# One-hot node matrix kept in edge order, its TensorE weights read with a step of eight elements

## The chip, the cores and the metric

One core of one Trainium2 chip runs one kernel. The metric is the device time of one execution in microseconds; a kernel's time is the median of several runs. Engines are named as in the profile: PE is TensorE's matmul, PEld its weight load, DVE is VectorE, ACT is ScalarE, POOL is GpSimd, SP issues DMAs.

## What is computed

A graph attention layer over 6250 nodes and 100000 edges sorted by target node, and then a mixture of experts on the nodes. Only the attention is touched:

```python
q = (xn @ Wq + bq).reshape(n, H, DH)
k = (xn @ Wk + bk).reshape(n, H, DH)
v = (xn @ Wv + bv).reshape(n, H, DH)
ep = ef @ We + be
scores = jnp.einsum('ehd,ehd->eh', q[dst], k[src] + ep[:, None, :]) * scale
scores = scores * ew[:, None]
m = jax.ops.segment_max(scores, dst, num_segments=n)
ex = jnp.exp(scores - m[dst])
s = jax.ops.segment_sum(ex, dst, num_segments=n)
attn = ex / s[dst]
out = jax.ops.segment_sum(attn[:, :, None] * v[src], dst, num_segments=n)
out = out.reshape(n, D) @ Wo + bo
```

Here D = 256, H = 8 heads, all of it in float32.

## The kernel before

The kernel has four stages: projections of all nodes to q, k and v (to about 215 us), the edges (to about 1390 us), the dense layers on the nodes, and the experts.

**The edge stage.** The edges go in 102 chunks of 1024 (EC), two chunks (u = 0 and 1) to a pair, 51 pairs in all. A chunk's edges lie on the 128 partitions, CH = 8 consecutive edges to a partition: edge 8p + j is row j of partition p. All target nodes of a chunk lie in a window of 128 nodes. POOL gathers the rows of k and v of each edge's source (L756, eight gathers a chunk) into `kv`, a slice of `arena`. The rows of q are not gathered: the window's 128 rows of q are loaded (`q_win`), and PE spreads them to the edges with a one-hot matrix, `queries` (L1097): for each j, weights of 128 nodes by the 128 edges 8p + j, times `q_win`, into two PSUM regions of four j each. A float32 matmul stands in the profile as two weight loads and two matmuls, so the eight matmuls of a chunk are 16 instructions of each kind; after each four j the semaphore `q_ps` goes up.

**Where the one-hot matrix comes from.** `hot_nodes` on ACT makes it in two instructions. L885 writes `far_n`, the distance of each edge's target from each node of the window, [128 nodes, 1024 edges] in bfloat16. L888 turns it into ones and zeros in float32, `hot_n`, a slice of `hots`. `far_n` is in edge order (p outside, j inside); L888 reads it with j outside, so the 128 edges that one matmul takes lie side by side in `hot_n` and eight elements apart in `far_n`. A second one-hot matrix, `hot_e` (L895, L899), has edges on the partitions and serves the sums per node (`node_sums`, L1130).

**The order of the work.** Each engine's list is written out by hand in its `slot(k, r, i)`, run by `pair_slots` in a loop over three pairs at a time; one slot finishes pair k - 1 while it begins pair k. On PE a slot is: `across` (L1113, the maxima turned), `queries(k, 0)`, `across_cuts` (L1105), `back` (L1120), `edge_keys(k, 1)` (L1087), `queries(k, 1)`, `features` (L1079), `node_sums` of pair k - 1 with u = 0, `edge_keys`, `features`, `node_sums` with u = 1. On DVE: `add_edge_keys` (L1521), `chunk_maxima` (L1553, L1554), `prepare_pair`, `multiply` (L1530, keys times queries, one instruction for each four j, each waiting for `q_ps`), `less_maxima` (L1562, L1564), `scores` (L1534), `weigh_values` (L1569), and again for u = 1, with `weigh` and `group_maxima` (L1540, L1546, L1547) at the end. On ACT: `cuts`, `hot_edges(k - 1, 0)`, `across_cuts`, `hot_nodes(k + 1, 0)`, `exps(k - 1)` (L903, L906), `hot_edges(k - 1, 1)`, `features`, `hot_nodes(k + 1, 1)`, `sums`. `hot_n` has two buffers, one for each u, and is written a slot ahead of its use. SP loads the next `dst_row` when `hot_n_rdy` says that L888 is done.

Two weight loads that exist already read with a step: in `across`, `Mm[:, j:XC:CH]` is 16 columns, eight float32 elements apart; in `across_cuts`, `cutc[:, f, :]` is 16 columns side by side.

Of the kernel before, what the change touches and what calls it, by code (L numbers as in the profile page):

```python
# [5 lines left out]
N, D, H, ED, FF = 6250, 256, 8, 64, 1024  # L6
# [29 lines left out]
CH = 8  # L36
EC = CH * P
# [43 lines left out]
def gnn_moe_program(nc, x, src, dst, ef, ew, Wq, bq, Wk, bk, Wv, bv, We, be, Wo, bo, g1, b1n, g2, b2n,  # L81
                    W1, b1, W2, b2, alpha, beta, gm, bm, Wr, br, M1, mb1, M2, mb2, out):
    f32, i32, i16, bf16 = mybir.dt.float32, mybir.dt.int32, mybir.dt.int16, mybir.dt.bfloat16
    ALU, ACT, AX = mybir.AluOpType, mybir.ActivationFunctionType, mybir.AxisListType
# [10 lines left out]
    with ExitStack() as ctx:  # L95
        def sb(name, shape, dt=f32):
            return ctx.enter_context(nc.sbuf_tensor(name, shape, dt))
# [95 lines left out]
        far_n = sb("far_n", [P, EC], bf16)  # L193
        far_e = sb("far_e", [P, EC], bf16)
        q_win = sb("q_win", [P, 2, D])
# [14 lines left out]
        assert 2 * XW <= EC  # L210

        hots = sb("hots", [P, 4 * EC])
        hot_n = [hots[:, u * EC:(u + 1) * EC].rearrange("n (j p) -> n j p", j=CH) for u in range(2)]
        hot_e = [hots[:, (2 + u) * EC:(3 + u) * EC].rearrange("p (j n) -> p j n", j=CH) for u in range(2)]
        attn_T, x1_T, x3_T = (across_of(hots, j) for j in range(3))
        x1_nd = tiles_of(hots, 3)
# [66 lines left out]
        def bank(b, n=1):  # L283
            return ps[:, b * 512:(b + n) * 512]

        EF_BANK, EP_BANK, Q_BANK, MAX_BANK, SEG_BANK = 0, 1, 2, 6, 7
# [138 lines left out]
        def tiles_in(g):  # L425
            return NT if g < NG - 2 else (TILES - (NG - 2) * NT) // 2
# [10 lines left out]
        def pair_slots(engine, slot):  # L437
            for k in range(RING):
                slot(k, k, 0)
            with engine.Fori(1, PAIRS // RING - 1) as i:  # L440
                for r in range(RING):
                    slot(i * RING + r, r, i)
            for k in range(PAIRS - RING, PAIRS + 1):
                slot(k, k % RING, k // RING)

        def runs(k):
            return not (isinstance(k, int) and (k < 0 or k >= PAIRS))

        def wait(engine, of, count):
            if not (isinstance(count, int) and count <= 0):  # L450
                engine.wait_ge(of, count)
# [350 lines left out]
        def _(act):  # L802
# [54 lines left out]
            with act.Else():  # L857
# [22 lines left out]
                def hot_nodes(k, u, r):  # L880
                    c = 2 * k + u
                    act.wait_ge(rel_rdy, k + 1)
                    act.wait_ge(drow_ld[u], 16 * (k + 1))
                    wait(act, hot_n_rdy, c)
                    nc.scalar.activation(far_n[:, :], dst_row[:, u, :], ACT.Abs, bias=nfc[:, r, 2 + u:3 + u]).then_inc(far_done, 1)  # L885
                    wait(act, q_ps, 2 * (c - 2) + 2)
                    act.wait_ge(far_done, c + 1)
                    nc.scalar.activation(hot_n[u], far_n[:, :].rearrange("n (p j) -> n j p", j=CH), ACT.Relu,  # L888
                                         bias=ones[:, 0:1], scale=-1.0).then_inc(hot_n_rdy, 1)

                def hot_edges(k, u, r):
# [23 lines left out]
                for u in range(2):  # L915
                    features(0, u)
                    hot_nodes(0, u, 0)
# [74 lines left out]
        def _(pe):  # L992
# [10 lines left out]
            for c0, c1 in ((0, 512), (512, 3 * D)):  # L1003
                for k in range(2):
                    last = nc.tensor.matmul(ps[:, 2 * 512 + c0:2 * 512 + c1], shift_cols[:, k, :], wqkv[:, k, c0:c1], start=k == 0, stop=k == 1)
# [23 lines left out]
            for f in range(3):  # L1029
                last = nc.tensor.matmul(bank(7)[0:1, f * P:f * P + NCH], first[:, f:f + 1], ident[0:NCH, 0:NCH], start=True, stop=True)  # L1030
# [11 lines left out]
            for c in range(GC):  # L1042
                for k in range(2):
                    last = nc.tensor.matmul(bank(7)[:, P + c:P + c + 1], w1[:, k, c * P:(c + 1) * P], ln2[:, 1, k:k + 1], start=k == 0, stop=k == 1)
# [25 lines left out]
            with pe.Else():  # L1070

                def features(k, u):
                    c = 2 * k + u
                    pe.wait_ge(ef_ld[u], 16 * (k + 1))
                    wait(pe, efT_rdy, c)
                    if u == 0:
                        wait(pe, cut2_rdy, k)
                    for j in range(CH // 2):
                        last = nc.tensor.transpose(bank(EF_BANK)[:, j * P:(j + 1) * P], efb[:, u, j * P:(j + 1) * P], ident[:, :])  # L1079
                    last.then_inc(efT_ps, 1)  # L1080

                def edge_keys(k, u):
                    c = 2 * k + u
                    pe.wait_ge(efT_rdy, c + 1)
                    wait(pe, k_added, c)
                    for j in range(CH // 2):
                        last = nc.tensor.matmul(bank(EP_BANK)[:, (u * CH + 2 * j) * DH:(u * CH + 2 * j + 2) * DH], efT[:, u, j * P:(j + 1) * P], weblk[:, :], start=True, stop=True)  # L1087
                    last.then_inc(ep_ps, 1)

                def queries(k, u):  # L1090
                    c = 2 * k + u
                    pe.wait_ge(hot_n_rdy, c + 1)
                    pe.wait_ge(qwin_ld[u], 16 * (k + 1))
                    for n in range(2):
                        wait(pe, q_used, 2 * c + n - 1)
                        for j in range(CH // 2):
                            last = nc.tensor.matmul(bank(Q_BANK + 2 * n, 2)[:, j * D:(j + 1) * D], hot_n[u][:, n * (CH // 2) + j, :], q_win[:, u, :], start=True, stop=True)  # L1097
                        last.then_inc(q_ps, 1)

                def across_cuts(k):  # L1100
                    pe.wait_ge(cut_rdy, k + 1)
                    pe.wait_ge(efT_rdy, 2 * k + 2)
                    pe.nop(nofuse=True)
                    for f in range(2):
                        last = nc.tensor.transpose(bank(EF_BANK)[0:2 * H, f * P:(f + 1) * P], cutc[:, f, :], ident[:, :])  # L1105
                    last.then_inc(ct_ps, 1)

                def across(k):
                    pe.wait_ge(group_max, k + 1)
                    pe.nop(nofuse=True)  # L1110
                    ends = bank(MAX_BANK)[0:2 * H, 0:2 * P].rearrange("q (p f) -> q f p", f=2)
                    for f, j in enumerate((0, CH - 1)):
                        last = nc.tensor.transpose(ends[:, f, :], Mm[:, j:XC:CH], ident[:, :])  # L1113
                    last.then_inc(mt_ps, 1)

                def back(k):
                    pe.wait_ge(chunk_max, k + 1)
                    pe.nop(nofuse=True)
                    for f in range(2):
                        last = nc.tensor.transpose(bank(MAX_BANK)[:, 2 * P + f * 2 * H:2 * P + (f + 1) * 2 * H], G2[:, f:2 * P:2], ident[0:2 * H, 0:2 * H])  # L1120
                    last.then_inc(bt_ps, 1)

                def node_sums(k, u, r):
                    c = 2 * k + u
                    pe.wait_ge(exp_done, c + 1)
                    pe.wait_ge(pv_done, c + 1)
                    pe.wait_ge(hot_e_rdy, c + 1)
                    wait(pe, osb_rdy, c)
                    for j in range(CH):
                        last = nc.tensor.matmul(bank(SEG_BANK)[:, 0:ACC], hot_e[u][:, j, :], kv[2 * r + u][:, j, 0:ACC], start=j == 0, stop=j == CH - 1)  # L1130
                    last.then_inc(seg_ps, 1)

                for u in range(2):
                    features(0, u)
                edge_keys(0, 0)

                def slot(k, r, i):
                    before = (r - 1) % RING
                    if runs(k - 1):
                        across(k - 1)  # L1140
                    if runs(k):
                        queries(k, 0)
                        across_cuts(k)
                    if runs(k - 1):
                        back(k - 1)
                    if runs(k):
                        edge_keys(k, 1)
                        queries(k, 1)
                    if runs(k + 1):
                        features(k + 1, 0)  # L1150
                    if runs(k - 1):
                        node_sums(k - 1, 0, before)
                    if runs(k + 1):
                        edge_keys(k + 1, 0)
                        features(k + 1, 1)
                    if runs(k - 1):
                        node_sums(k - 1, 1, before)

                pair_slots(pe, slot)
# [62 lines left out]
            for g in range(NG):  # L1222
                n = tiles_in(g)
# [649 lines left out]
```

## Time and profile before

| | |
|---|---|
| median of 3 runs | 2333.81 us (2333.72 to 2338.61) |
| the profiled execution, its own time | 2335.23 us |
| its span in the trace | 2333.6 us |
| busy share of the span: PE, PEld, DVE, ACT, POOL | 86%, 70%, 75%, 48%, 49% |
| mean granted clock of TensorE | 0.948 of full |
| L888 | 102 instructions, 222.2 us |
| L1097, matmuls | 1632 instructions, 393.7 us |
| L1097, weight loads | 1632 instructions, 314.1 us |

A group of instructions is read as line, engine, operation, written tile <- read tiles, and how many; then the busy time, the mean duration, and the time that the engine stood idle just before them with what ended it. Matmuls are pipelined and their durations overlap, so the pace of a row of matmuls is read from the time that the whole row takes, less the last one, over the number of steps between. The profiled execution took 1.6 us more than its span and is 0.06% above the median.

### The profile page before, as it was taken

The page shows a single profiled execution, that of the slowest core. Times are in us where ns is not written, and L with a number is a line of the kernel's source. Part 1 is how long each engine was busy: PE and PEld are TensorE (multiplying, and loading weights), DVE is VectorE, ACT ScalarE, POOL GpSimd, SP SyncE. Part 2 cuts the span into 40 slices and gives each one's busy share as a digit, 9 for nine tenths or more (in the row PEclk, how much of TensorE's full clock was granted, in tenths as well). Part 3 has the DMA queues.
Part 4 walks back from the last instruction along what each step waited for, and adds up shares of the span by engine and source line. Part 5 has one row for each costly group of instructions (what it writes and reads, how often), then busy time and mean ns, then how long its engine had stood idle before and what let it go on. Part 6 is the DMA issues. An engine that isn't in the chain of part 4 may idle for free.

```text
span 2333.6 us, 35763 instructions
## 1 busy us (share of the span) xinstructions
PE 2013.3 (86%) x9433; PEld 1628.5 (70%) x9433; DVE 1746.4 (75%) x3123; ACT 1112.8 (48%) x2116; POOL 1150.8 (49%) x1128
## 2 busy tenths in 40 slices
PE   4887788888888888888888869999999769999994
PEld 2555677677776677767676757777777658888883
DVE  5774899999999999999999974666666634444442
ACT  0001677767677777777777742222222123333331
POOL 1112776767666676666766700233333424444442
PEclk8998899999999999999999999999999879999997
DMA  5655888888888888888888821333332234444445
GB/s 176 231 187 192 288 284 263 258 259 262 257 265 253 266 263 256 259 260 263 257 260 262 259 84 57 101 119 127 106 101 86 89 95 74 73 74 73 73 72 139
DMA packets 243491, 427.18 MB, mean 183 GB/s; under 512 B 45183, under 2 KB 151576, under 8 KB 243017
## 3 DMA queue, kind: packets, MB, share of 16 engines
q0 software_dynamic: 86656, 242.19, 36.8%
q1 hardware_dynamic: 154392, 176.87, 24.2%
q10 hardware_dynamic: 2353, 7.04, 0.8%
q8 instruction: 41, 0.67, 0.1%
q14 instruction: 49, 0.40, 0.1%
HBM read 346.04 MB, written 86.34 MB: 185 GB/s over the span
## 4 chain that ended last, share of the span: by engine, by line
PE 47%; DVE 31%; issue 16%; POOL 2%; DMA 1%; DVEq 1%; ACT 0%; POOLq 0%; SPq 0%
PE ps L1268 8%; PE ps L1278 8%; PE ps L1097 8%; DVE arena L1530 7%; PE ps L1209 7%; DVE S L1534 7%; PE ps L1191 7%; DVE arena L1569 6%; DVE arena L1521 5%; PE ps L1176 2%; DVE Mm L1562 2%; PE ps L996 1%; PE ps L1258 1%; DVE Fm L1546 1%; PE ps L1204 1%
## 5 line engine op out<-in xcount | busy, mean ns | idle before, releaser
L756 POOL DMA_INDIRECT arena<-kv_rows,epk x816 | 786.6, 964 | 360.7 <-issue 242.0
L1130 PE MATMUL ps<-arena,hots 128*128 128x264 f32 x1632 | 421.9, 416 | 110.4 <-issue 105.0
L1130 PEld LDWEIGHTS ps<-arena,hots 128*128 128x128 f32 x1632 | 327.2, 206 | 181.9 <-issue 123.4
L1097 PE MATMUL ps<-q_win,hots 128*128 128x256 f32 x1632 | 393.7, 396 | 0.4 <-DVE arena L1530 0.4
L1097 PEld LDWEIGHTS ps<-q_win,hots 128*128 128x128 f32 x1632 | 314.1, 197 | 49.7 <-issue 3.9
L797 POOL DMA_INDIRECT sum_rows<-arena,to_node x112 | 191.8, 1713 | 248.0 <-DVE arena L1833 197.5
L716 POOL TENSOR_TENSOR rs<-ve,half 128x3 f32<-128x3 f32 (+3 forms) x60 | 54.1, 901 | 447.7 <-DVE ve L1642 278.9
L895 ACT ACTIVATE far_e<-iota,negrel 128x128 bf16<-128x128 f32 x816 | 248.8, 389 | 0.0
L1521 DVE TENSOR_TENSOR arena<-arena,ps 128x2048 f32<-128x2048 f32 x102 | 232.0, 2274 | 20.3 <-DMA arena<-kv_rows,epk 17.8
L1530 DVE TENSOR_TENSOR arena<-arena,ps 128x1024 f32<-128x1024 f32 x204 | 240.3, 1216 | 5.9 <-PE ps L1097 5.8
L986 ACT ACTIVATE arena<-ps,b_st 128x256 f32<-128x256 f32 x224 | 106.0, 473 | 272.4 <-PE ps L1268 272.4
L1534 DVE TENSOR_REDUCE S<-arena 128x64 f32<-128x2048 f32 x102 | 233.0, 2284 | 1.8
L1569 DVE TENSOR_TENSOR arena<-arena,ps 128x2048 f32<-128x2048 f32 x102 | 232.4, 2279 | 0.3 <-ACT ps L903 0.3
L888 ACT ACTIVATE hots<-far_n,ones 128x1024 f32<-128x1024 bf16 x102 | 222.2, 2179 | 3.9
L1268 PE MATMUL ps<-arena,hots 128*128 128x256 f32 x896 | 205.5, 383 | 1.3 <-ACT arena L978 1.3
L1278 PE MATMUL ps<-hots,arena 128*128 128x256 f32 x896 | 202.5, 379 | 0.0
L1268 PEld LDWEIGHTS ps<-arena,hots 128*128 128x128 f32 x896 | 172.0, 192 | 25.8 <-ACT arena L978 2.0
L1191 PE MATMUL ps<-hots,w 128*128 128x384 f32 (+1 forms) x544 | 179.9, 480 | 0.9 <-ACT hots L948 0.9
L1278 PEld LDWEIGHTS ps<-hots,arena 128*128 128x128 f32 x896 | 166.1, 190 | 20.3
L1829 DVE TENSOR_TENSOR arena<-ps,arena 128x512 f32<-128x512 f32 x56 | 38.7, 691 | 188.8 <-PE ps L1278 188.8
L1209 PE MATMUL ps<-w,arena 128*128 128x256 f32 x784 | 176.0, 381 | 0.0
L1209 PEld LDWEIGHTS ps<-w,arena 128*128 128x128 f32 x784 | 146.5, 190 | 18.5
(213 smaller groups left out, 2613.2 us busy)
## 6 DMA issues: line engine op xcount, KB each, us to landing
efb<-in_edge_attr SPq DMA_DIRECT2D x102, 256.0 KB, 4.7
dst_row<-dst SPq DMA_DIRECT2D x102, 256.0 KB, 4.6
arena<-xs_rows SPq DMA_DIRECT2D x56, 260.0 KB, 3.3
acc_rows<-osb SPq DMA_DIRECT2D x102, 132.0 KB
arena<-kv_rows,epk POOLq DMA_INDIRECT x816, 4.5
q_win<-q_rows SPq DMA_DIRECT2D x102, 128.0 KB, 3.6
kv_rows<-early SPq DMA_DIRECT2D x49, 256.0 KB, 2.3
arena<-in_L_ffn_W SPq DMA_DIRECT2D x16, 512.0 KB, 4.5
```

The source lines that it names most:

```text
L756: pool.indirect_dma_start(kv[2 * r + u][:, j, :], None, kv_rows[:, :], bass.IndirectOffsetOnAxis(ap=epk[:, r, u, j, 0:1].bitcast(i32), axi ...
L895: ins = nc.scalar.activation(far_e[:, j * P:(j + 1) * P], iota[:, :], ACT.Abs, bias=negrel[:, r, u, j:j + 1])
L1097: last = nc.tensor.matmul(bank(Q_BANK + 2 * n, 2)[:, j * D:(j + 1) * D], hot_n[u][:, n * (CH // 2) + j, :], q_win[:, u, :], start=True, st ...
L1130: last = nc.tensor.matmul(bank(SEG_BANK)[:, 0:ACC], hot_e[u][:, j, :], kv[2 * r + u][:, j, 0:ACC], start=j == 0, stop=j == CH - 1)
L1191: last = nc.tensor.matmul(bank(4 + c % 2)[:, 0:n * P], w1[:, k, c * P:(c + 1) * P], x1_T[:, k, 0:n * P], start=k == 0, stop=k == 1)
L1209: last = nc.tensor.matmul(bank(6, 2)[:, t * D:(t + 1) * D], hid_nd[:, c, t * P:(t + 1) * P], w2[:, c, :], start=c == 0, stop=c == GC - 1)
L1268: last = nc.tensor.matmul(bank(c)[:, 0:MT], m1_st[i % 2][:, k, c * P:(c + 1) * P], xs_T[i % 2][:, k, :], start=k == 0, stop=k == 1)
L1278: last = nc.tensor.matmul(bank(5 + i % 2)[:, t * D:(t + 1) * D], hid[i % 2][:, c, t * P:(t + 1) * P], m2_st[i % 2][:, c, :], start=c == 0, ...
L1521: nc.vector.tensor_tensor(keys, keys, bank(EP_BANK)[:, u * CH * DH:(u + 1) * CH * DH].rearrange("p (j d) -> p j d", j=CH).unsqueeze(2) .to ...
L1530: nc.vector.tensor_tensor(keys, keys, bank(Q_BANK + 2 * n, 2).rearrange("p (j n) -> p j n", j=CH // 2), ALU.mult).then_inc(q_used, 1)
L1534: pairs.step(nc.vector.tensor_reduce(S[:, r, u * CH * H:(u + 1) * CH * H].rearrange("p (h j) -> p j h", h=H), kv[2 * r + u][:, :, D:2 * D] ...
L1569: nc.vector.tensor_tensor(values, values, weight_ps[:, u, :, :].unsqueeze(3).to_broadcast([P, CH, H, DH]), ALU.mult).then_inc(pv_done, 1)
```

## The change

`hot_n` is written in the order of `far_n`: L888 reads and writes 1024 elements side by side. The matmuls of `queries` take their weights from it as 128 elements, eight float32 elements (32 bytes) apart. The number and order of instructions on every engine stay, as do sizes, buffers and semaphores; no line number moves.

```diff
@@ -210,7 +210,7 @@
         hots = sb("hots", [P, 4 * EC])
-        hot_n = [hots[:, u * EC:(u + 1) * EC].rearrange("n (j p) -> n j p", j=CH) for u in range(2)]
+        hot_n = [hots[:, u * EC:(u + 1) * EC] for u in range(2)]
@@ -885,7 +885,7 @@
                     act.wait_ge(far_done, c + 1)
-                    nc.scalar.activation(hot_n[u], far_n[:, :].rearrange("n (p j) -> n j p", j=CH), ACT.Relu,
+                    nc.scalar.activation(hot_n[u], far_n[:, :], ACT.Relu,
                                          bias=ones[:, 0:1], scale=-1.0).then_inc(hot_n_rdy, 1)
@@ -1094,7 +1094,7 @@
                         for j in range(CH // 2):
-                            last = nc.tensor.matmul(bank(Q_BANK + 2 * n, 2)[:, j * D:(j + 1) * D], hot_n[u][:, n * (CH // 2) + j, :], q_win[:, u, :], start=True, stop=True)
+                            last = nc.tensor.matmul(bank(Q_BANK + 2 * n, 2)[:, j * D:(j + 1) * D], hot_n[u][:, n * (CH // 2) + j:EC:CH], q_win[:, u, :], start=True, stop=True)
                         last.then_inc(q_ps, 1)
```

## Rows read from the trace of the kernel before

**Rows 1.** Busy time by stretch, the steady part of the edges; columns in its head

```profile
core 0: us, PE busy (x) PEld busy (x) DVE busy (x) ACT busy (x) POOL busy (x), PEclk, DMA share, GB/s
260.00:1350.00 1090.00, 929.56 (x4566) 770.74 (x4565) 1048.56 (x968) 804.12 (x1554) 754.62 (x783) 0.96 0.85 262
```

**Rows 2.** What DVE waited for, 250 to 1390 us: total us, times, longest

```profile
DVE Fm L1546 <- DVE S L1540: 8.7, 51, 0.2
DVE arena L1530 <- PE ps L1097: 5.8, 8, 0.9
DVE arena L1521 <- DMA arena<-kv_rows,epk: 2.3, 1, 2.3
...
DVE arena L1569 <- ACT ps L903: 0.3, 1, 0.3
```

**Rows 3.** Groups of ACT: busy us, mean ns | idle before, releaser

```profile
L888 ACT ACTIVATE hots<-far_n,ones 128x1024 f32<-128x1024 bf16 x102 | 222.2, 2179 | 3.9
L899 ACT ACTIVATE hots<-far_e,ones 128x1024 f32<-128x1024 bf16 x102 | 117.2, 1149 | 6.0 <-ACT far_e L895 0.4
```

**Rows 4.** Timeline of one pair: start us, us, instruction, [idle before]; x16 merged

```profile
927.51 3.71 PE L1097 MATMUL ps<-q_win,hots 128*128 128x256 f32 x16
...
931.37 0.41 PE L1120 MATMUL ps<-ident,G 16*128 16x16 f32 x2
...
932.65 3.67 PE L1097 MATMUL ps<-q_win,hots 128*128 128x256 f32 x16
...
938.92 5.49 PE L1130 MATMUL ps<-arena,hots 128*128 128x264 f32 x16 [2.16 <-issue]
```

**Rows 5.** The same pair, DVE and ACT

```profile
930.88 2.35 DVE L1530 TENSOR_TENSOR arena<-arena,ps 128x1024 f32<-128x1024 f32 x2
...
932.93 2.20 ACT L888 ACTIVATE hots<-far_n,ones 128x1024 f32<-128x1024 bf16 x1
...
933.15 0.88 DVE L1562 COPY_PREDICATED Mm<-epk,ps 128x128 f32<-128x128 int32 x2
934.14 0.29 DVE L1564 TENSOR_TENSOR S<-S,Mm 128x128 f32<-128x128 f32 x1
...
934.35 2.28 DVE L1534 TENSOR_REDUCE S<-arena 128x64 f32<-128x2048 f32 x1
935.02 0.27 ACT L903 ACTIVATE ps<-S 128x128 f32<-128x128 f32 x1
...
936.54 2.27 DVE L1569 TENSOR_TENSOR arena<-arena,ps 128x2048 f32<-128x2048 f32 x1
```

**Rows 6.** The instructions of L1097, L1113 and L1105: ns min/median/max

```profile
L1097 PEld LDWEIGHTS ps<-q_win,hots x1632: 186/190/337, 229.7 to 1361.9; 128*128 128x128 f32 x182
...
L1113 PEld LDWEIGHTS ps<-ident,Mm x102: 91/92/96, 250.8 to 1375.5; 128*16 128x16 f32 x102
...
L1105 PEld LDWEIGHTS ps<-ident,cutc x102: 89/90/91, 234.4 to 1357.2; 128*16 128x16 f32 x102
```

**Rows 7.** Timeline, weight loads in a row without a long matmul between

```profile
931.71 0.97 PEld L1087 LDWEIGHTS ps<-weblk,efT 128*128 128x128 f32 x8
...
949.49 0.12 PEld L1113 LDWEIGHTS ps<-ident,Mm 128*16 128x16 f32 x2 [0.66 <-issue]
```

**Rows 8.** Timeline, the first pair

```profile
226.53 2.13 ACT L888 ACTIVATE hots<-far_n,ones 128x1024 f32<-128x1024 bf16 x1
...
229.76 5.04 PE L1097 MATMUL ps<-q_win,hots 128*128 128x256 f32 x16
...
232.31 2.29 DVE L1521 TENSOR_TENSOR arena<-arena,ps 128x2048 f32<-128x2048 f32 x1 [12.93 <-DMA arena<-kv_rows,epk]
...
234.86 2.35 DVE L1530 TENSOR_TENSOR arena<-arena,ps 128x1024 f32<-128x1024 f32 x2
```

## The prediction, made before the changed kernel ran

> **What bounds the kernel now.** I read first the busy times of the steady part of the edge stage, since both touched instructions lie there and nowhere else. Of 1090 us DVE is busy 1048.6, PE 929.6, ACT 804.1 [rows 1]: DVE works 96% of the time, PE stands still 15%, ACT 26%. DVE is the bound. Next I read what DVE waited for, because only those waits can be given back: over the whole stage 5.8 us for the queries of PE (8 times of 51 pairs), 2.3 us for a gather, 0.3 us for ACT; the largest item, 8.7 us in 51 equal pieces, is the gap between two instructions of its own that depend on each other [rows 2]. The reader is to see two things. ACT, which the change relieves, held DVE up for 0.3 us. PE, whose weight loads the change makes harder, is the one other engine that DVE waits for at all, and how near it is has to be measured.
>
> That measure is in the timeline of one pair. The 16 matmuls of queries(k, 0) end at 927.51 + 3.71 = 931.22 us [rows 4]. The two halves of L1530 take 2.35 us from 930.88 on [rows 5], so the second, which needs the last of those matmuls, starts halfway at about 932.05: a slack of 0.8 us. L1120 follows queries(k, 0) on PE and ends at 931.78; its reader L1562 starts at 933.15: a slack of 1.4 us. queries(k, 1) is not wanted by DVE for many microseconds, and behind it PE stands idle 2.16 us before L1130 [rows 4], which starts when L1569 ends, at 936.54 + 2.27 = 938.81. So a slower queries(k, 0) is free up to 0.8 us in most pairs; in the 8 pairs where L1530 already waits every nanosecond is paid.
>
> **What is removed: the step in L888.** L888 takes 2179 ns, and L899, the same operation on the same shape and types read side by side, takes 1149 ns [rows 3]. I take 1149 for the new L888: 102 x 1.03 = 105 us less of ACT. On the path that is worth nothing. L888 writes a slot ahead of its use, so queries do not wait for it. What stands behind it in ACT's queue is the exponential L903, at 935.02, for an input that L1564 finishes at 934.43 [rows 5]: it will start some 0.6 us earlier, but its reader L1569 stands behind L1534 on DVE until 936.63 and cannot use that. Next behind come L899 and the copies, whose readers on PE wait for DVE in that place. In the first pair L888 does stand before the first queries (226.53, then 229.76), but DVE there waits 12.93 us for the gathers and is in L1521 until 234.60, and its first L1530 starts at 234.86 [rows 8]: 1 us earlier queries can give that one row 0.26 us at the most. SP's next load of dst_row moves forward by 1 us into a queue that nobody waits for. Sum of the gain: 0, at most this 0.26 and the 0.3 us of rows 2.
>
> **What is added: a step of 32 bytes in 1632 weight loads.** What counts is not how long a load lasts but how fast loads can follow each other, against the matmul that covers them. The matmuls of L1097 follow each other every (3.67 - 0.38)/15 = 0.219 us [rows 4]. A row of loads with only short matmuls between, L1087, runs at (0.97 - 0.19)/7 = 0.111 us a load [rows 7]. So a load may become 0.105 us longer, nearly double, before it shows at all, and it may grow by 0.8/16 = 0.05 us more before an ordinary pair lets DVE wait. The point of decision is a load every 0.27 us, 2.4 times the present pace.
>
> The trace holds no load of 128 columns with this step; it does hold one of 16 columns with exactly this step, L1113, beside one of 16 columns without, L1105. Their durations are 92 and 90 ns [rows 6]. That is 2 ns on 16 columns, 16 ns on 128: a load every 0.127 us, hidden wholly. This is the lower bound, and the cost is 0. From above there are two rows. The first is ACT's: the step of 16 bytes in L888 costs (2179 - 1149)/1024 = 1.006 ns an element. The same on 128 columns is 129 ns, a load every 0.240 us, 0.021 over the matmul's 0.219: 0.34 us in each row of 16. Paid in the 8 pairs without slack that is 2.7 us, and with the last pair, where both queries lie on the chain, some 3.5 us. The second is that two loads of L1113 together take 0.12 us, so the second started 0.028 us after the first [rows 7]; if that was all needed for 16 columns, 128 need 0.224 us, and with 5 ns of rounding 0.264. That last value is 0.045 over the cover, 0.72 us a row, still inside the slack: 8 x 0.72 = 5.8 us, 7 with the last pair. Below nothing there is no mechanism in the load itself: its cover does not shrink, and a hidden load cannot give time back.
>
> I take the lower value, 0, because L1113 is the only row of this engine, of this type and of this step; a doubled cost per column (0.8 ns more on each of 16) would have made it 13 ns longer than L1105, and it is 2. Even if I am wrong by the price of ACT, the result is 3.5 us, less than the 0.2% (4.7 us) which is about what a measurement of this kernel can tell from no change.
>
> A rule of the Trainium skill speaks against the change here: "SBUF — State Buffer", in "Door 1: The DMA port swizzle", says that SBUF is read in lines of 16 bytes, that a step is free only while accesses share a line (up to 4 float32), and that each access to a new line pays. The trace agrees for ACT, with L888 at 2179 against 1149 ns; for TensorE L1113 with 92 against 90 ns does not show it. The page gives no price.
>
> **Sum.** Against the profiled execution: 2335.2 - 0 (ACT) + 0 (loads) = 2335.2; that execution was 1.4 us above the median, so for the median 2333.8, with 2337 at ACT's price and 2341 at the upper bound of L1113.
>
> **Rivals.**
> *The step costs TensorE more than ACT, and slower is the result.* L888's step is 16 bytes and made it 2179/1149 = 1.9 times as long [rows 3]; the new step is 32 bytes. If each doubling of the bytes costs that factor again, the load goes from 0.111 us to 0.111 x 1.9 x 1.9 = 0.40 us, 0.18 over its cover, and each row of 16 takes 2.9 us more. The second L1530 of every pair then waits 2.9 - 0.8 = 2.1 us, 51 x 2.1 = 107 us; and PE has 5.8 us more a pair against 15% of a pair's 1140/51 = 22.4 us, 3.3 us, of idle time, so by PE's own work it is 51 x 2.5 = 128 us. Time: 2441 to 2462. For it speaks that the slowdown of L888 is real and that PE is what DVE waits for; against it L1113: at 0.40 us for 128 columns its 16 would need 50 ns, and its second load started after 28 [rows 7]. It decides from 0.27 us a load on; below that it is nothing. The rule of the Trainium skill above would make a penalty of some size certain, since the new step leaves the line at every element. Chance 0.10.
> *The loads cost ACT's price or up to 0.264 us.* The mechanism above, 2337 to 2341. Chance 0.19.
> *The ACT time does come back.* If the earlier start of ACT's later work moved PE's rows so that the 8 waits for L1097 and the one for a gather vanish, 5.8 + 2.3 = 8.1 us would go: 2325.7. Those waits are not ended by ACT in rows 2, so I see no way but a shift of phases; half of it, 2329.7, is more likely than all. Chance 0.07.
> *The change does not do what it says:* L888 stays at 2.2 us because something else than its step made it slow. L899 speaks against it, and the time would be 2333.8 all the same, so it is inside the forecast.
>
> **How the numbers follow.** The forecast, nothing on the path, has 0.64; with the 0.19 of the dearer loads, 0.10 of the load of 0.40 us and 0.07 of a gain that makes 1. Faster by over 0.2% (below 2329.1): 0.05, most of the gain case. Slower by over 0.2% (above 2338.5): 0.10 for the load of 0.40 us, 0.07 for the upper part of the dearer loads, 0.03 for the spread of the runs, whose highest was 2338.61: 0.20. Within: 0.75. The range goes from 2328, half of the possible gain and the spread, to 2342, the upper bound of L1113 and the spread; it leaves out the load of 0.40 us and the far end of the gain.
>
> **What the profile after would show.** L888 near 1149 ns and ACT's busy time near 1008 us instead of 1112.8. The weight loads of L1097: near 206 ns if I am right, near 320 at ACT's price, above 350 if the rival holds. The rows of 16 matmuls still at 3.7 us in the first case, 4.0 to 4.4 in the second, 6.6 in the third. DVE's wait for L1097 still near 5.8 us in 8 pieces; 51 pieces would show the rival. L903 some 0.6 us earlier with no change in when L1569 starts. Wrong would I be if a load lasts no longer than its cover but the matmuls still slow down, for instance because the matmul's own reading suffers from the load's.

## The result: slower by half a per cent

The changed kernel took 2347.28 us (median of 4, 2346.56 to 2351.58) beside 2334.78 us for the kernel before (2333.72 to 2338.61): 1.0055 of it, 95% interval 1.0039 to 1.0071. The forecast was 2333.8 and its range ended at 2342. The profiled execution took 2347.38 us, its span is 2345.7, 12.1 more than before. Rows of the page of the changed kernel, as line, engine, operation and count, busy us and mean ns, idle us just before with its releaser:

```profile
span 2345.7 us, 35763 instructions
...
PE 2033.7 (87%) x9433; PEld 1694.4 (72%) x9433; DVE 1746.4 (74%) x3123; ACT 1013.9 (43%) x2116; POOL 1155.2 (49%) x1128
...
L1097 PE MATMUL ps<-q_win,hots 128*128 128x256 f32 x1632 | 451.5, 434 | 0.4 <-DVE arena L1530 0.4
L1130 PE MATMUL ps<-arena,hots 128*128 128x264 f32 x1632 | 386.8, 391 | 65.6 <-issue 60.3
L1097 PEld LDWEIGHTS ps<-q_win,hots 128*128 128x128 f32 x1632 | 412.6, 335 | 19.8 <-issue 3.6
...
L1530 DVE TENSOR_TENSOR arena<-arena,ps 128x1024 f32<-128x1024 f32 x204 | 241.1, 1216 | 17.6 <-PE ps L1097 17.5
```

What DVE waited for, 250 to 1400 us (total us, times, longest), answering [rows 2]:

```profile
DVE arena L1530 <- PE ps L1097: 17.5, 18, 1.1
DVE Fm L1546 <- DVE S L1540: 8.6, 50, 0.2
DVE arena L1521 <- DMA arena<-kv_rows,epk: 3.2, 1, 3.2
...
DVE arena L1569 <- ACT ps L903: 0.3, 1, 0.3
```

The instructions of L888 and the weight loads of L1097, ns min/median/max, answering [rows 3, 6]:

```profile
L888 ACT ACTIVATE hots<-far_n,ones x102: 1147/1149/1152, 224.8 to 1355.1; 128x1024 f32<-128x1024 bf16 x102
...
L1097 PEld LDWEIGHTS ps<-q_win,hots x1632: 312/336/343, 228.3 to 1373.6; 128*128 128x128 f32 x182
```

Three things are to be seen. L888 did fall to 1149 ns, ACT is 98.9 us less busy, and DVE got nothing of it. DVE's own busy time is the same to 0.1 us; its wait for L1097 went from 5.8 us in 8 pieces to 17.5 us in 18 pieces, and these 11.7 us are nearly the whole loss of 12.1 us in the span. And L1130, which the change does not touch, became faster, from a mean of 416 to 391 ns, while L1097 became slower by more than its loads ask. The last is the clue. The timeline of PE in the changed kernel, the steady case first and then a pair that stalls:

```profile
593.19 0.38 PE L1113 MATMUL ps<-ident,Mm 128*16 128x128 f32 x2 [1.93 <-DVE Mm L1547]
593.41 4.20 PE L1097 MATMUL ps<-q_win,hots 128*128 128x256 f32 x16
...
599.04 4.14 PE L1097 MATMUL ps<-q_win,hots 128*128 128x256 f32 x16
...
604.82 3.80 PE L1130 MATMUL ps<-arena,hots 128*128 128x264 f32 x16 [1.20 <-issue]
...
615.39 0.38 PE L1113 MATMUL ps<-ident,Mm 128*16 128x128 f32 x2 [1.93 <-DVE Mm L1547]
615.60 5.65 PE L1097 MATMUL ps<-q_win,hots 128*128 128x256 f32 x16
```

Two rows of the kernel before stand beside them: a row of 16 that stalled DVE there too, and L1113 in the slot that follows the L1130 of 5.49 us [rows 4]:

```profile
477.27 5.40 PE L1097 MATMUL ps<-q_win,hots 128*128 128x256 f32 x16
...
949.52 0.38 PE L1113 MATMUL ps<-ident,Mm 128*16 128x128 f32 x2 [0.27 <-DVE Mm L1547]
```

A row of 16 takes 4.14 to 4.20 us where it took 3.67 to 3.71 [rows 4]: 0.47 to 0.49 us more. By the starts of its matmuls in the trace, they follow each other every 0.240 us in place of 0.216, which makes 14 x 0.024 = 0.34 us; another 0.13 us lies between the first and the second (0.440 in place of 0.315), where no matmul of the row covers the slower load yet. That alone leaves 0.3 us of the slack of 0.8. But the row at 615.60 takes 5.65 us, and its like before the change took 5.40, only 0.25 us less. The granted clock says why; below, before and after, the same stretches of a pair with their busy times and PEclk, the third number from the right (DMA share and GB/s stand behind it). The kernel before, L1130 at 938.90 and queries(k, 0) at 477.30:

```profile
938.90:944.40 5.50, 5.48 (x18) 4.42 (x19) 5.50 (x4) 3.93 (x4) 2.91 (x4) 0.69 0.96 330
477.30:482.60 5.30, 5.30 (x19) 4.25 (x18) 4.44 (x6) 3.70 (x11) 4.11 (x4) 0.68 0.77 219
```

The changed kernel, L1130 at 604.80 and queries(k, 0) at 615.60:

```profile
604.80:608.60 3.80, 3.78 (x18) 3.28 (x19) 3.80 (x2) 2.35 (x3) 2.89 (x4) 1.00 0.96 319
615.60:621.20 5.60, 5.60 (x20) 4.78 (x18) 4.47 (x6) 3.74 (x11) 4.21 (x5) 0.70 0.72 233
```

In each slot PE stands idle twice: before L1130 of u = 0 (2.16 us before, 1.20 after in these pairs) and before L1113 (1.93 us in both). In some slots the granted clock falls for a stretch to half, 1.2 GHz, about where one of these idle times ends. After the first it falls over L1130, which DVE does not wait for; after the second it falls over queries(k, 0), the one row with little slack. Counted in the trace's record of the granted clock, by those that begin between 250 and 1390 us, the kernel before has 30 such stretches in 51 pairs, 8 of them over queries(k, 0); the changed one has 18, and 17 of them lie there. All 8 waits of DVE before, and all 18 after, fall into pairs with such a stretch over queries(k, 0) (one pair after has two). The reading is that the longer rows of L1097 fill the first idle time, and so the clock falls less often, but in the costly place. A stretch over L1130 also makes L1130 longer and so takes from the second idle time, 0.27 us in place of 1.93 at 949.52; whether that shields the queries behind it was not tested.

### The profile page after: what moved, and what is told of

Same layout as the page of the kernel before. It is cut to its first block, busy times and chain, and to the rows that moved or that the text cites. A ratio compares the mean times of both kernels' runs of the same rounds, so it can differ in the third digit from the quotient of the medians.

```text
span 2345.7 us, 35763 instructions
## 1 busy us (share of the span) xinstructions
PE 2033.7 (87%) x9433; PEld 1694.4 (72%) x9433; DVE 1746.4 (74%) x3123; ACT 1013.9 (43%) x2116; POOL 1155.2 (49%) x1128
## 4 chain that ended last, share of the span: by engine, by line
PE 44%; DVE 29%; issue 21%; POOL 2%; DMA 1%; DVEq 1%; ACT 0%; POOLq 0%; SPq 0%
PE ps L1268 8%; PE ps L1278 8%; PE ps L1209 7%; PE ps L1191 7%; PE ps L1097 6%; DVE S L1534 6%; DVE arena L1530 6%; DVE arena L1569 6%; DVE arena L1521 5%; PE ps L1176 2%; DVE Mm L1562 2%; PE ps L996 1%; PE ps L1258 1%; DVE Fm L1546 1%; PE ps L1204 1%
## 5 line engine op out<-in xcount | busy, mean ns | idle before, releaser
L1097 PE MATMUL ps<-q_win,hots 128*128 128x256 f32 x1632 | 451.5, 434 | 0.4 <-DVE arena L1530 0.4
L1130 PE MATMUL ps<-arena,hots 128*128 128x264 f32 x1632 | 386.8, 391 | 65.6 <-issue 60.3
L1097 PEld LDWEIGHTS ps<-q_win,hots 128*128 128x128 f32 x1632 | 412.6, 335 | 19.8 <-issue 3.6
L1130 PEld LDWEIGHTS ps<-arena,hots 128*128 128x128 f32 x1632 | 303.9, 191 | 124.2 <-issue 77.0
L1530 DVE TENSOR_TENSOR arena<-arena,ps 128x1024 f32<-128x1024 f32 x204 | 241.1, 1216 | 17.6 <-PE ps L1097 17.5
L1268 PEld LDWEIGHTS ps<-arena,hots 128*128 128x128 f32 x896 | 172.2, 192 | 25.9 <-ACT arena L978 2.0
L1021 PE MATMUL ps<-early,norms 128*128 128x512 f32 (+1 forms) x392 | 135.7, 503 | 19.0 <-ACT norms L826 16.9
```

The source lines that it names most:

```text
L1268: last = nc.tensor.matmul(bank(c)[:, 0:MT], m1_st[i % 2][:, k, c * P:(c + 1) * P], xs_T[i % 2][:, k, :], start=k == 0, stop=k == 1)
L1530: nc.vector.tensor_tensor(keys, keys, bank(Q_BANK + 2 * n, 2).rearrange("p (j n) -> p j n", j=CH // 2), ALU.mult).then_inc(q_used, 1)
```

## The experiments

The theory, formed from the two traces: (a) a load every 0.24 us lengthens each row of 16 by 0.47 us, which in itself is inside the slack; (b) it also shortens PE's idle time before L1130, so that the low stretches of the clock move to queries(k, 0); (c) DVE pays for each of them, and 0.2 us more than before because of (a). Rivals: the earlier end of L888 moved the work; or the longer loads cost DVE directly.

### The two halves of the change apart

First the changed kernel with its matmuls reading their weights side by side, so that only L888 is new:

```diff
-    last = nc.tensor.matmul(..., hot_n[u][:, n * (CH // 2) + j:EC:CH], q_win[:, u, :], start=True, stop=True)
+    last = nc.tensor.matmul(..., hot_n[u][:, (n * (CH // 2) + j) * P:(n * (CH // 2) + j + 1) * P], q_win[:, u, :], start=True, stop=True)
```

> L888 reads and writes side by side, as in the changed kernel, but the matmuls of L1097 take 128 elements side by side as weights, as before. The queries are therefore spread to the edges in another order than the reference's; no instruction is left out. Theory (the load's step is the cause): the rows of 16 matmuls stay at 3.7 us, DVE waits for L1097 some 6 us in 8 pieces, and the time is that of the kernel before, 2333 to 2338 us. Rival (the earlier end of L888 moves ACT's later work and with it PE's idle time and the low stretches of its clock): DVE's wait for L1097 rises to 12 us or more and the time is 2340 or above, with no change in the loads.

Measured: 2334.29 us beside 2335.45, ratio 0.9991 (0.9982 to 1.0000). DVE waited for L1097 6 times:

```profile
DVE arena L1530 <- PE ps L1097: 4.5, 6, 0.9
```

The faster L888 gives at most 0.2% and costs nothing. That rival is out. Then the changed kernel with the step put back into L888, so that only the weight loads are new:

```diff
-    nc.scalar.activation(hot_n[u], far_n[:, :], ACT.Relu,
+    nc.scalar.activation(hot_n[u].rearrange("n (j p) -> n j p", j=CH), far_n[:, :].rearrange("n (p j) -> n j p", j=CH), ACT.Relu,
```

> The weights of L1097 are read eight elements apart, as in the changed kernel, and L888 reads with its step and takes 2.2 us, as before. The queries are spread to the edges in another order than the reference's; no instruction is left out. Theory (the load's step is the cause): a load every 0.240 us in place of the matmul's 0.216, DVE's wait for L1097 at 15 to 19 us, the time 2344 to 2349 us. Rival (ACT is needed for it): DVE's wait stays below 10 us and the time below 2340.

Measured: 2348.04 us beside 2335.45, ratio 1.0048 (1.0034 to 1.0061), and

```profile
DVE arena L1530 <- PE ps L1097: 18.4, 22, 1.1
```

The step in the weight loads makes the whole loss, without any help from ACT.

### Work in PE's idle time

Six more float32 matmuls, whose result nobody reads, at one of the two idle times. Into the changed kernel, before L1113:

```diff
+                def filler(count, b):
+                    for _ in range(count):
+                        nc.tensor.matmul(bank(b)[:, 0:P], ident[:, :], ident[:, :], start=True, stop=True)
...
                         node_sums(k - 1, 1, before)
+                    if runs(k + 1) and runs(k - 1):
+                        wait(pe, q_used, 4 * k + 3)
+                        filler(6, Q_BANK)
```

> The changed kernel, with six further float32 matmuls of 128 x 128 by 128 at the end of each of PE's slots, in the 1.9 us in which PE waits for the maxima before L1113; their result is read by nobody. Theory (a low stretch of TensorE's clock falls on queries(k, 0) after this idle time and is what DVE pays for; the load every 0.240 us alone stays inside the slack of 0.8 us): the low stretches over L1097 go, DVE's wait for L1097 falls from 17.5 us to below 4, and the time is 2329 to 2336 us. Rival (the longer loads cost DVE directly, whatever the clock): the wait stays at 12 us or more, and the time stays at 2343 to 2350, or rises if the added matmuls are in the way.

Measured: 2329.20 us beside 2335.45, ratio 0.9972 (0.9960 to 0.9983). DVE's list of waits has no entry for L1097 left:

```profile
DVE Fm L1553 <- DVE S L1547: 8.7, 51, 0.2
DVE arena L1528 <- DMA arena<-kv_rows,epk: 2.7, 1, 2.7
DVE arena L1528 <- issue: 2.7, 14, 0.2
DVE G L1560 <- PE ps L1113: 0.7, 1, 0.7
```

The steady part, 260 to 1350 us, has a granted clock of 1.00 where it had 0.96 [rows 1] (the last three numbers are the clock, the DMA share and GB/s):

```profile
260.00:1350.00 1090.00, 996.53 (x5175) 898.90 (x5173) 1053.66 (x975) 712.62 (x1565) 758.98 (x784) 1.00 0.83 262
```

PE has more work, each load of L1097 is as slow as in the changed kernel (a median of 336 ns), and the time is 18 us lower. DVE pays nothing for the slower loads as long as the clock stays up over them.

The kernel before, with the same filling in the same place:

> The kernel before, with the same six further matmuls before L1113 whose result nobody reads; no load has a step. Theory (once no low stretch of the clock falls on queries(k, 0), a load every 0.240 us fits into the slack of 0.8 us and costs nothing): DVE's wait for L1097 near 0, the time 2327 to 2331 us, within 2 us of the changed kernel with the same filling. Rival (the step has a direct price of its own, whatever the clock): this kernel is 5 us or more below the changed kernel with the filling, 2324 or less.

Measured: 2330.05 us beside 2333.87, ratio 0.9982 (0.9973 to 0.9991); DVE waits for L1097 once, 0.3 us. With and without the step the filled kernels lie within 1 us (2329.20 and 2330.05), or 0.9972 and 0.9982 of the kernel before as it ran beside each, with overlapping intervals. It also shows that the low stretches do no harm where DVE does not wait: 24 are left here, none over queries(k, 0), and L1130 runs at a mean of 419 ns.

The opposite, in the kernel before: the six matmuls before L1130, in the idle time of 2.2 us, and no step anywhere.

```diff
+                        wait(pe, osb_rdy, 2 * (k - 1))
+                        filler(6, SEG_BANK)
                         node_sums(k - 1, 0, before)
```

> The kernel before, with six further float32 matmuls of 128 x 128 by 128 in the other idle time of PE's slot, the 2.2 us before the first node_sums (L1130); their result is read by nobody. No load has a step. Theory (before the change the clock mostly fell after this idle time, over L1130, where it is free; if PE is busy there it falls after the idle time before L1113 and so over queries(k, 0)): fewer low stretches over L1130, more over L1097, DVE's wait for L1097 from 5.8 us to 10 to 15, the time 2338 to 2345 us, so that the kernel before gets slower without any slower load. Rival (the step of the loads is all of it): DVE's wait stays near 6 us and the time at 2333 to 2337.

Measured: 2339.62 us beside 2335.45, ratio 1.0023 (1.0014 to 1.0032). The profiled execution was the fastest of its 11, 2336.69 us; in it

```profile
DVE arena L1536 <- PE ps L1097: 9.0, 13, 0.8
```

and the group of L1130 in its list of lines:

```profile
L1130 PE MATMUL ps<-arena,hots 128*128 128x264 f32 x1632 | 384.7, 389 | 38.0 <-issue 35.2 <-DVE arena L1575 0.6 <-ACT osb L913 0.6
```

So the kernel before gets slower by matmuls that stand in idle time and do not fill it up (0.82 us are left before the L1130 at 941.79), and it shows the same signature as the change: L1130 down from 416 to 389 ns, the waits for L1097 from 8 to 13 pieces. Of 14 low stretches none lies over L1130 any more and 12 lie over queries(k, 0). The size in this one profile, 9.0 us, is just below what was expected, and its span is only 1.4 us above that of the kernel before; the median lies inside the expected range. This is the run that shows (b) apart from any slow load.

Three matmuls in place of six in the changed kernel, before L1113:

> The changed kernel with three further matmuls before L1113 in place of six, so that some 1.2 us of the idle time of 1.9 us stay. Theory (the clock falls over queries(k, 0) because of how long PE stood idle just before): part of the low stretches come back, DVE's wait for L1097 between 3 and 14 us, the time 2332 to 2343. Rival (any work in that gap is enough, for instance because it only must be cut in two): the wait below 2 us and the time 2328 to 2331, as with six.

Measured: 2327.45 us beside 2337.46, ratio 0.9963 (0.9949 to 0.9976), no wait for L1097 left in the edge stage, mean clock 1.00 from 260 to 1350 us. The timeline shows how little work was added:

```profile
648.20 3.73 PE L1130 MATMUL ps<-arena,hots 128*128 128x264 f32 x16
651.76 0.83 PE L1135 MATMUL ps<-ident 128*128 128x128 f32 x6
653.86 0.38 PE L1113 MATMUL ps<-ident,Mm 128*16 128x128 f32 x2 [1.26 <-DVE Mm L1554]
```

My expectation missed: 1.26 us of idle time are left, and no low stretch came back over queries(k, 0). Two are left in all, one over L1130 at 265 us and one at the very end of the stage. The rival, that any work in the gap is enough, agrees with this run. The kernel has the lowest median of this study, below both the kernel before and the changed one; its interval overlaps that of the six matmuls, so three are not shown to be better than six.

### The step in one chunk of each pair

The change for one u alone, once for 0 and once for 1:

```diff
+                    if u == 0:
+                        hot, far = hots[:, u * EC:(u + 1) * EC], far_n[:, :]
+                    else:
+                        hot, far = hot_n[u], far_n[:, :].rearrange("n (p j) -> n j p", j=CH)
+                    nc.scalar.activation(hot, far, ACT.Relu, bias=ones[:, 0:1], scale=-1.0).then_inc(hot_n_rdy, 1)
...
+                            weights = hots[:, u * EC + at:(u + 1) * EC:CH] if u == 0 else hot_n[u][:, at, :]
```

> The change for the second chunk of each pair only: queries(k, 1), which DVE wants 7 us later, read with the step; queries(k, 0) and their L888 are as before. Theory: no slack of DVE is touched, but the idle time before L1130 shrinks by 0.38 us, so that somewhat more of the low stretches of the clock fall on queries(k, 0): DVE's wait for L1097 at 6 to 10 us in pieces no longer than 0.9 us, the time 2335 to 2340. Rival (loads that take longer than their cover cost only where DVE waits for them): the wait at 6 us and the time that of the kernel before.

Measured: 2342.34 us beside 2333.87, ratio 1.0033 (1.0022 to 1.0044). No row that DVE waits for has a slow load here, and still (its L1102 is queries, its L1535 multiply)

```profile
DVE arena L1535 <- PE ps L1102: 11.3, 17, 0.8
```

No piece is longer than before, 11.3/17 = 0.66 us each, but there are 17. The direction is as expected; the wait and the time are both above the expected ranges.

> The change for the first chunk of each pair only: queries(k, 0), which have the slack of 0.8 us, read with the step; queries(k, 1) and their L888 are as before. Theory: each row of 16 of u = 0 takes 0.38 us longer and each stall of DVE grows by as much, and the idle time before L1130 shrinks by half of what it does with both. DVE's wait for L1097 at 11 to 16 us, the time 2340 to 2345. A reading by which all of the price is the placing of the clock's low stretches would give the same time as for the second chunk alone.

Measured: 2349.82 us beside 2333.87, ratio 1.0064 (1.0051 to 1.0078), and

```profile
DVE arena L1535 <- PE ps L1102: 20.1, 21, 1.2
```

A miss: I expected a wait of 11 to 16 us and a time of 2340 to 2345. Each piece is 0.96 us, as with the whole change, but there are 21. The two halves also differ in the way in which the theory wants it: with the step in queries(k, 0) the longest piece is 1.2 us, without it 0.8, so the slower loads do add to each stall once there is one, and the placing of the low stretches is not all of the price. That half of the change costs as much as all of it shows that the number of low stretches over queries(k, 0) does not follow simply from the length of one idle time.

The same count in every trace, one profiled execution each:

| kernel | low stretches | over queries(k, 0) | DVE's waits for them |
|---|---|---|---|
| before | 30 | 8 | 8, 5.8 us |
| changed | 18 | 17 | 18, 17.5 us |
| L888 side by side only | 29 | 6 | 6, 4.5 us |
| step in the loads only | 19 | 19 | 22, 18.4 us |
| changed, six matmuls before L1113 | 1 | 0 | 0 |
| changed, three matmuls before L1113 | 2 | 0 | 0 |
| before, six matmuls before L1113 | 24 | 0 | 1, 0.3 us |
| before, six matmuls before L1130 | 14 | 12 | 13, 9.0 us |
| step for u = 0 only | 26 | 20 | 21, 20.1 us |
| step for u = 1 only | 21 | 15 | 17, 11.3 us |

Except for the single 0.3 us, every wait lies in a pair with a low stretch over queries(k, 0); a pair can have two waits, one for each half of L1530.

### What a step costs a weight load

Rows of 16 loads, step by step, covered only by matmuls of 8 columns, between rows of ordinary matmuls:

```diff
+            for _ in range(8):
+                nc.tensor.matmul(probe[:, 0:8], w2_flat[:, 0:1*P:1], ident[:, 0:8], start=True, stop=True)
+            for _ in range(4):
+                nc.tensor.matmul(probe, ident[:, :], w2[:, 0, :], start=True, stop=True)
...
+            for _ in range(8):
+                nc.tensor.matmul(probe[:, 0:8], w2_flat[:, 0:16*P:16], ident[:, 0:8], start=True, stop=True)
```

> The kernel before, with rows of 16 weight loads of 128 float32 columns with a step of 1, 2, 3, 4, 5, 6, 8, 12 and 16 elements, each row with matmuls of 8 columns as its only cover, in the idle time of PE ahead of the edges; their results are read by nobody. The time is some 50 us longer for them. Theory (a step is free while neighbours share a line of 16 bytes, and each access to a new line costs the same whatever the distance): a load every 0.11 us for 1 and 2 elements, 0.24 us for 4, 5, 6, 8, 12 and 16, and 3 in between. Rival (the price grows with the distance): 0.24 us at 8 and more at 12 and 16, less at 4.

Measured, the rows of loads in the timeline, with steps of 1, 2, 3, 4, 5, 6, 8, 12 and 16 elements in this order:

```profile
232.40 1.97 PEld L1053 LDWEIGHTS ps<-ident,w 128*128 128x128 f32 x16
...
235.91 2.06 PEld L1057 LDWEIGHTS ps<-ident,w 128*128 128x128 f32 x16
...
239.52 2.92 PEld L1061 LDWEIGHTS ps<-ident,w 128*128 128x128 f32 x16
...
245.52 3.85 PEld L1065 LDWEIGHTS ps<-ident,w 128*128 128x128 f32 x16
...
252.45 3.61 PEld L1069 LDWEIGHTS ps<-ident,w 128*128 128x128 f32 x16
...
259.14 3.70 PEld L1073 LDWEIGHTS ps<-ident,w 128*128 128x128 f32 x16
...
265.92 3.96 PEld L1077 LDWEIGHTS ps<-ident,w 128*128 128x128 f32 x16
...
272.96 4.34 PEld L1081 LDWEIGHTS ps<-ident,w 128*128 128x128 f32 x16
...
280.38 3.78 PEld L1085 LDWEIGHTS ps<-ident,w 128*128 128x128 f32 x16
```

Less the last load and over 15 steps this is a load every 0.12 us at a step of 1 and 2, 0.18 at 3, and 0.22 to 0.24 at 4, 5, 6 and 8, 0.26 at 12; the row with 16 elements, 0.23, ran with a granted clock of 0.50, so it does not compare. The price is complete at 4 elements and does not grow from there to 8; at 12 it is a little higher than the theory says, and at 16 it stays open. The Trainium skill, "SBUF — State Buffer", "Door 1: The DMA port swizzle", calls a step of up to 4 float32 free. For TensorE's weight loads this run shows 4 elements at the full price of 8, and only 2 as free.

## Why the prediction was wrong, step by step

**What bounds the kernel.** Right. DVE is the bound, only its waits can move the time, and 11.7 of the 12.1 us of loss in the span are in the wait that I had named as the near one, L1530 for L1097.

**ACT's 105 us are worth nothing.** Right: 98.9 us less busy time, L888 at 1149 ns, and with that half alone 0.9991 of the time.

**The load's pace.** I had three values, 0.127 us from L1113's duration, 0.240 from ACT's price for a step, 0.264 from the spacing of L1113's two loads. I took the first, and put 0 into the sum. The one that I put aside was right: 0.24. The signs that I had listed for it came, too: rows of 16 at 4.14 to 4.20 us, inside 4.0 to 4.4. ACT's price per element, 1.0 ns, carried over to TensorE exactly enough, (0.242 - 0.119)/128 = 0.96 ns in the probe, and the spacing bound held too. The error was to read L1113's duration: 2 ns more on 16 columns say nothing on the pace, though on 128 columns the duration rose too, from a median of 190 to 336 ns. Where three rows speak on a price and two agree, the third should not have been taken because it is nearest in kind.

**What the pace costs.** This is the step that failed, more than the pace itself. The sum had 0 for the loads, at ACT's price I had written 3.5 us, and it was 12.5. The row of 16 grew by 0.47 us, not 0.34, because its first load has no cover (0.13 us), which I had left out; even so it stayed inside the slack of 0.8. But I took "the 8 pairs without slack" as fixed. They were not 8 pairs by nature; they were the pairs in which the clock had fallen over queries(k, 0), after PE's own idle time. I never looked at what made them stall. Nor is "every nanosecond" of the 0.34 us paid there: a stalled row grew by 0.25 us, from 5.40 to 5.65, because at the low clock the matmuls go every 0.427 us and hide the load. By pieces: 8 of 5.8/8 = 0.73 us became 18 of 0.97. The number makes 10 x 0.73 = 7.3 us, the size 18 x 0.25 = 4.5, together, but for rounding, the 11.7 that DVE lost.

**Idle time on PE as cover.** I used the 2.16 us before L1130 as a place in which the longer queries(k, 1) vanish. They did, and that was part of the damage: the step for that chunk alone costs 0.33%.

**The rivals.** The load of 0.40 us did not come. Dearer loads inside the slack were the true case, with the wrong price. A shift of phases was in my list only as a gain; it came as a loss, and by PE's idle time, not by ACT. That the filled kernels lie at 2327.45 to 2330.05, near the 2329.7 that I had put for half of the gain, confirms nothing of it: they lose DVE's waits for L1097 by added matmuls.

**What stays open.** Why three small matmuls are enough to keep the clock up, and why the step for the first chunk alone (2349.82 us) costs no less than the whole change, was not settled. That the low stretches over L1097 carry the loss is shown by filling either idle time; the rule by which they fall was not sought, so their number in a new kernel can't be forecast from this.

## What to carry to other kernels

Where one engine waits for TensorE with less than a microsecond to spare, ask for every stall which clock TensorE had and where it stood idle before: idle time there is not free cover, since filling one gap can move the low clock onto the row that matters. A weight load of 128 float32 columns with a step of four to twelve elements went at half its pace (0.22 to 0.26 us in place of 0.12); under matmuls of 256 float32 columns a step of eight made a row of 16 13% longer (4.14 us in place of 3.67), and taking the step out of ACT to put it there is worth nothing unless ACT is waited for. Three small matmuls in the gap before the critical row took the changed kernel from 0.5% above the old one to 0.4% below it. That gain is not the change's: six of them made the kernel before 0.2% faster as well, and three were not tried there.

## What the hardware did that I had not expected

In the changed kernel the granted clock fell over queries(k, 0) after idle times of no more than 1.93 us, and with 0.83 us of work in that gap, six instructions, it no longer fell there in any pair. Rows of loads with a step of 3 to 12 elements, covered by matmuls of 8 columns, were each followed by a low stretch although the engine was busy all the time; the first line is such a row, the second the ordinary matmuls behind it (clock third from the right):

```profile
245.50:249.00 3.50, 3.50 (x17) 3.48 (x15) 0.00 (x0) 0.00 (x0) 2.75 (x3) 0.98 0.71 226
249.30:252.40 3.10, 3.10 (x8) 2.53 (x9) 0.00 (x0) 0.00 (x0) 2.41 (x3) 0.50 0.67 210
```

The duration of a 16-column load does not show a step (92 against 90 ns) that a 128-column load shows at once (336 against 190).
